# VectorE splits the next unit's x before it scales the sine and cosine tables

**Profiler page.** One profiled execution on the slowest core, in us unless ns is written; L12 is line 12 of the kernel. 1 busy time (PEld: TensorE's weight loads), 2 busy tenths in 40 slices (PEclk: granted clock), 3 DMA queues, 4 the chain that ended last, 5 costly groups with the idle time before them and its releaser, 6 DMA issues.

```text
span 1239.8 us, 24168 instructions
## 1 busy us (share of the span) xinstructions
PE 1143.3 (92%) x8880; PEld 952.7 (77%) x8880; DVE 794.4 (64%) x1547; ACT 539.2 (43%) x1713; POOL 517.8 (42%) x714
## 2 busy tenths in 40 slices
PE   1689999999999999979999999989999999999995
PEld 1567888788787888758788888778888878778875
DVE  7898867768678553155566454643767767667664
ACT  6334334443344422243444333232655555555654
POOL 3577766766667672043333232322222232132131
PEclk9989999999999999989999999999999999999996
DMA  6022222222222222697775554515517357266161
GB/s 277 26 94 94 85 110 101 104 110 86 111 95 109 103 102 85 233 300 197 219 214 191 163 150 143 153 51 128 112 41 171 73 113 150 58 145 127 46 134 41
DMA packets 67557, 156.45 MB, mean 126 GB/s; under 512 B 12784, under 2 KB 30320, under 8 KB 65904
## 3 DMA queue, kind: packets, MB, share of 16 engines
q1 hardware_dynamic: 67440, 154.91, 42.6%
HBM read 68.50 MB, written 57.02 MB: 101 GB/s over the span
## 4 chain that ended last, share of the span: by engine, by line
PE 74%; DVE 14%; ACT 5%; issue 4%; DMA 1%; POOL 1%; DVEq 0%; SPq 0%; POOLq 0%; ACTq 0%
PE psum L823 23%; PE psum L2213 11%; PE psum L1377 10%; PE psum L2204 6%; PE psum L2268 4%; PE psum L2256 3%; PE psum L798 2%; PE psum L1333 2%; PE psum L1354 1%; PE psum L2251 1%; PE psum L1318 1%; PE psum L1362 1%; DVE turn L520 1%; PE psum L2248 1%; DVE y_low L1219 1%
## 5 line engine op out<-in xcount | busy, mean ns | idle before, releaser
L1846 ACT ACTIVATE probs<-psum,row_max 128x128 f32<-128x128 f32 (+1 forms) x384 | 142.9, 386 | 66.3 <-DVE row_max L2009 64.1
L1119 ACT ACTIVATE square_scratch<-psum 128x128 f32<-128x128 f32 x192 | 51.0, 278 | 145.6 <-PE psum L1355 145.6
L2142 POOL TENSOR_TENSOR h_rows<-h_rows,y_normed 128x512 f32<-128x512 f32 x24 | 30.8, 1284 | 177.7 <-DVE y_normed L2026 177.7
L2120 POOL TENSOR_TENSOR picked_rows<-picked_rows 128x768 f32<-128x768 f32 (+1 forms) x64 | 61.5, 960 | 96.1 <-DVE picked_rows L1991 92.3
L2009 DVE TENSOR_REDUCE row_max<-psum 128x2 f32<-128x384 f32 (+1 forms) x128 | 76.8, 601 | 37.8 <-PE psum L2258 24.3
L753 POOL TENSOR_TENSOR stage<-stage 128x512 f32<-128x512 f32 x48 | 81.1, 1710 | 37.5 <-DVE stage L629 37.5
L1295 POOL TENSOR_TENSOR rr<-ss,consts_r 128x3 f32<-128x3 f32 x64 | 14.9, 232 | 190.1 <-ACT square_scratch L1119 185.4
L1377 PE MATMUL psum<-wo_high,y_high 128*128 128x512 f32 x192 | 79.2, 413 | 0.8 <-issue 0.8
L1201 DVE SCALAR_TENSOR_TENSOR s_t<-psum,consts_r 128x384 f32<-128x384 f32 (+1 forms) x128 | 55.7, 478 | 37.9 <-PE psum L1333 32.3
L1846 ACT ACTIVATION_READ_ACCUMULATOR probs<-psum,row_max 128x1 f32 x384 | 79.2, 206 | 0.0
L798 PE MATMUL psum<-m,basis 128*128 128x64 f32 x384 | 48.5, 282 | 33.1 <-DVE basis L280 27.4
(11 more groups left out here) (275 smaller groups left out, 3458.9 us busy)
## 6 DMA issues: line engine op xcount, KB each, us to landing
qk<-stage SPq DMA_DIRECT2D x24, 512.0 KB, 2.6
v<-stage SPq DMA_DIRECT2D x24, 512.0 KB, 2.6
g<-gate_rows SPq DMA_DIRECT2D x24, 512.0 KB, 2.6
qk_rows<-qk SPq DMA_DIRECT2D x16, 512.0 KB, 7.0
q_stack_odd<-q_t_high SPq DMA_DIRECT2D x32, 224.0 KB
q_stack_odd<-q_t_low SPq DMA_DIRECT2D x32, 224.0 KB
h_tok<-h_rows SPq DMA_DIRECT2D x24, 256.0 KB, 2.0
q_stack_even<-q_t_high SPq DMA_DIRECT2D x24, 224.0 KB
```

The lines of the kernel that those rows point to most:

```text
L1119: last = nc.scalar.activation(sqs[:, h % 2, t], psum[:, OB[h % 3], t * RV:(t + 1) * RV], ACT.Square, accum_out=ss[:, h % 2, t:t + 1])
L1846: last = nc.scalar.activation(pr[:, g % 2, c], psum[:, s_bank(g), c], ACT.Exp, bias=mx[:, g % 3, x:x + 1], accum_out=dsum[:, t, h:h + 1])
L2120: return G.tensor_tensor(sel[:, x, :, 0:n], sel[:, x, :, 0:n], sel[:, x, :, n:2 * n], ALU.add)
```

**Timings so far.**

- time, median of 3: 1240.72 us (1240.02 to 1241.21)
- the profiled execution's own time: 1241.55 us
- its span: 1239.8 us
- mean granted TensorE clock: 0.985
- TensorE busy: 1143.3 us, 92%
- VectorE busy: 794.4 us, 64%
- ScalarE busy: 539.2 us, 43%
- GpSimd busy: 517.8 us, 42%
- chain that ended last: PE 74%, DVE 14%, ACT 5%, issue 4%

**Reference program.**

```python
h = _L0_tok_ref(log_dt, B_ri, inv_A_real, A_imag, x, 512)          # state-space kernel
h = h + _L0_attn_ref(_layernorm(h), Wq, Wk, Wv, Wg, Wo, g_norm)    # retention
h = h + _L0_ffn_ref(_layernorm(h), W_gate, W_qkv)                  # routed attention

# the first part, for each position h with 64 modes n:
dtA = A * dt[:, None]                    # A = -exp(inv_A_real) + 1j * A_imag
C = C * (jnp.exp(dtA) - 1.0) / A
V = jnp.exp(dtA[:, :, None] * ell)       # sines, cosines and a decay
K = 2.0 * jnp.einsum('chn,hnl->chl', C, V).real

# of the second part, what the first stage of the kernel does beside it:
q, k = _rope(x @ Wq), _rope(x @ Wk)      # x = _layernorm(h)
v, g = x @ Wv, x @ Wg
g = g * jax.nn.sigmoid(g)
```

**Modification.** In VectorE's `slot`, the call of `x_split` for unit u+1 moves from behind `scale` to ahead of it. Where a slot does not call `scale` (the odd slots, and the even ones from 20 on) the order of the instructions stays the same. No instruction is added or removed, and the other engines' programs stay as they are.

```diff
             if valid(step_of(u, 3)):
                 build(step_of(u, 3))
+            if valid(step_of(u, 1)) and u != (0, 1):
+                x_split(step_of(u, 1))
             if even(u) and valid(step_of(u, 4)):
                 scale(chunk(step_of(u, 4)))
-            if valid(step_of(u, 1)) and u != (0, 1):
-                x_split(step_of(u, 1))
             if valid(u):
                 gates(u, 0)
```

**After the run.** The kernel needs nearly the same time, 0.26% less.

The changed kernel took 1238.08 us (median of 22 runs) beside 1241.14 us for the kernel before (22 runs): a ratio of 0.9974, with a 95% interval of 0.9966 to 0.9982, so about 3.2 us faster (2.2 to 4.2). In a later session it took 1238.02 us beside 1241.65 us, ratio 0.9966 (0.9952 to 0.9981).

A forecast was written before the change was run, and what follows sets the result against it. TensorE was taken to bound the first stage, gapless except for five waits (6.0 us) for the low part of the next x. Shortening them by 4.3 us, the delay absorbed, gave 1240.72 - 4.3 = 1236.4 us, range 1234.0 to 1239.8.

The forecast's parts named there:

- The main cause: First stage, TensorE's five waits for the low part: each 0.93 us shorter, 4.7 us, taken as 4.3 us.
- The step that failed: Scaling 2.6 us later, ScalarE's next evacuation of h some 0.8 us late: expected to be absorbed, VectorE idling 3.60 us.
- the prediction's sum: Whole kernel: 1240.72 us less 4.3 us from the waits for the low part, 1236.4 us; nothing added for the later scaling.
- the term for slots 2 and 4: Their part of the 4.3 us expected from TensorE's five shortened waits for the low part in the first stage.
- The strongest way to the other side: First stage: ScalarE's 0.8 us delay reaches TensorE in nine slots, 7.2 against 4.3 us, 1243.6 us; chance of slower 0.08.

**Why the prediction was right in direction and range, and high in the size of the gain.**

The prediction said 1236.4 us, 4.3 us faster, range 1234.0 to 1239.8 us. Measured were 1238.08 us against 1241.14 us, 3.2 us by the ratio (2.2 to 4.2). A slot here is one step of the pipeline of the first stage, from a unit's first projection on TensorE to the next unit's. The scaling is VectorE's two multiplies of the sine and cosine tables, in the nine even slots from 2 to 18.

**The main cause, predicted and shown.** The kernel is faster because the low part of the next x reaches TensorE 0.93 us earlier in slots 8, 12 and 16, where TensorE had stood waiting for it. Each of these slots went from 20.57 or 20.58 to 19.64 or 19.65 us, 2.78 us together. The prediction read 0.93 us from the gap between the end of ScalarE's high part and the start of VectorE's split, and said that about 0.3 us of the wait would stay because the high part itself is late; 0.34 us stayed. With the split moved in slots 4, 8, 12 and 16 alone, the kernel was 0.34% faster (ratio 0.9966, 0.9952 to 0.9979), and all four slots took 19.64 us. With it moved only in slots 2, 6, 10, 14 and 18, nothing was gained (ratio 1.0014, 0.9999 to 1.0030), and slots 8, 12 and 16 stayed at 20.56 to 20.59 us.

**The step that failed.** The prediction said that the later scaling would be absorbed in the slots behind it: ScalarE's evacuation of h about 0.8 us late, and idle time of 3.60 us on VectorE to take it up. That idle time was read in slot 5. It is there in slot 9 too: it fell from 3.60 to 1.87 us after the change, and slot 9 took 19.27 us both times. But it is not there in slot 3, where VectorE has 24 small operations for the next group of positions between its row statistics and the rotation of q, and runs without a pause from the one to the other.

Moving the split in slot 2 made the scaling late, then ScalarE's evacuation in slot 3 (0.61 us late, its 1.79 us of idle time used up), then VectorE's rotation (0.73 us), then GpSimd, which begins behind the rotation and runs without a pause to its sum of the basis products (0.81 us late). TensorE waited 1.04 us for that sum in slot 4. Beside the later sum VectorE's angle reduction in slot 4 took 8.49 us instead of 7.54. With the split moved in slot 2 and not in slot 4 it was 8.47 us, and with slot 2 in the old order 7.54. So in both traces with the late sum ScalarE's high part came 19.20 us after the start of slot 4, instead of 18.27 us before. What slot 2 had gained, 0.9 us, was gone by the end of slot 4. That the sum lengthens the reduction is argued from these traces; no run moves the sum alone. In the prediction's sum this is the term for slots 2 and 4, about 1.5 us (0.6 and 0.93), of which about 0.6 us was left at full clock, an estimate from the rows below. The prediction read TensorE's waits for the low part only, and the wait that came anew was one for GpSimd's sum.

The two experiments on the parts show that slot 2 is where it comes from. With slot 2 in the old order TensorE did not wait for the sum in slot 4, and slot 5 began 1.0 us earlier than in the kernel before; with the split moved in slot 2 and not in slot 4, there was a wait of 1.02 us and slot 5 began 0.48 us later than before. Slots 7, 11 and 15 have the same small operations, but ScalarE's evacuation has more slack there: with the scaling put behind the first gate operation too, it still had 0.92 us of idle time ahead of it in slot 7, and slots 8, 12 and 16 kept 19.65 to 19.67 us.

**What was missing in the sum.** What slots 2 to 4 lost depends also on the granted clock, which the prediction left out. Behind waits for GpSimd's sum the clock sometimes fell to half. In one trace of the changed kernel that was in slot 4, behind the new wait: the mean clock of 144 to 147 us was 0.55, and slot 4 took 22.05 us. The low part was there at 155.89 us, so with TensorE at full clock slot 5 could have begun at about 155.94 us; it began at 157.41 us. Without the dip this trace would thus have been ahead of the kernel before by 0.6 us at slot 5 and by about 3.4 us behind slot 16, an estimate from those rows; with it, it was 2.0 us ahead at slot 23. The second trace of the changed kernel, with the dip in slot 2, was 1.7 us ahead there (502.41 against 504.06 us). The measured 3.2 us lies between; how often the dips come in runs without a trace is not known.

**The strongest way to the other side** was that ScalarE's delay reaches TensorE in each of nine slots, 7.2 us. It did so behind one of them, slot 2. With the split moved there and not in slot 4, it took back the 0.9 us that slot 2 had gained and 0.5 us more.

**Left open.** Of five traces of kernels with the split moved in slot 2, in whatever form, four show a stretch at a lower clock between 102 and 148 us; of the two traces with the old order there, none. This is too little to say that the order of slot 2 brings the dips, as the wait of 1.5 us that stood ahead of one of them is in the kernel before too, without a dip.

**To carry to other kernels.**

- What a swap on an engine gains is the gap between the input being ready and the operation starting, not the whole wait: the input's own lateness stays, and becomes the next bound. Here 0.93 of 1.27 us.
- Slack has to be read in the slot behind each changed one. A pipeline with a period of four slots has slots with extra work, and a delay that was free behind slot 4 was paid behind slot 2.
- Make such a change only where a wait is seen and the slot behind it has room. Moved in four slots instead of nine, the split kept 19.64 us in all four and brought no new wait. The totals do not tell it from the change in all nine (ratios 0.9966 and 0.9974, with overlapping intervals); the slots do.

**What the runs showed of the hardware.**

**VectorE beside GpSimd.** An operation of VectorE took about six times as long while GpSimd was at its sum of 128x1024. The kernel before, DVE and POOL in slot 4, then the same DVE operation in slot 6, where it does not meet the sum:

```profile
139.11 2.55 POOL L280 TENSOR_TENSOR basis<-basis 128x1024 f32<-128x1024 f32 x1
139.43 2.48 DVE L520 TENSOR_SCALAR turn<-turn 128x448 f32<-128x448 f32 x1
178.31 0.40 DVE L520 TENSOR_SCALAR turn<-turn 128x448 f32<-128x448 f32 x1
```

The operation ends (141.91 us) as the sum does (141.66 us). The angle reduction, 3.9 us in slot 6 (177.24 to 181.11), took 7.5 us in slot 4 (137.39 to 144.93), and the chain to the high part stands behind it; this is the likely reason why slots 4, 8, 12 and 16 were 1.4 us longer than 6, 10 and 14, argued and not shown by a run. With the split put between the two multiplies of the scaling, the cosines' multiply went from 1.70 to 2.73 us, as it ran beside a sum at 156.48 to 158.87 us. The Trainium skill, in "VectorE: DVE Perf Modes", section "Two Vector instructions with no wait between them", speaks of a second SBUF read interface of VectorE that is shared with GpSimd. The rows above, 2.48 us beside the sum and 0.40 us without it, agree with a shared path, and no run here shows which one it is.

**The clock behind short waits.** TensorE restarted after waits of 0.9 to 4.2 us for GpSimd's sum. Behind the first and longest (slot 1; 4.16 us in the kernel before) the clock fell in every trace, behind the second (slot 2) in three of seven, and behind the new one in slot 4 in one of two traces that have it. Two traces of one and the same kernel have it in different slots. The Trainium skill, in "TensorE: Matmul & The Clock Gate", section "What's actually happening", says of the slow matmuls at a kernel's start that their number varies from run to run. The two traces of the changed kernel show the same of dips in mid-kernel, with the clock at 0.55 in 144 to 147 us in one and at 1.00 there in the other.
